# A mixture-of-experts layer: one expert body with 13 widths chosen by branches, in place of seven bodies

**Profile.** How to read it: one execution, slowest core, us unless ns; L and a number is a source line. 1 busy time by engine, 2 the same in 40 slices (tenths; PEclk the granted TensorE clock), 3 DMA queues, 4 the chain that set the end, 5 groups by cost and what they waited for, 6 DMA issues and landing times.

```text
span 1256.8 us, 16771 instructions
## 1 busy us (share of the span) xinstructions
PE 1047.8 (83%) x5058; PEld 829.5 (66%) x5059; DVE 683.8 (54%) x1016; ACT 526.4 (42%) x882; POOL 311.5 (25%) x251
## 2 busy tenths in 40 slices
PE   1136789788699539999999999899897996999994
PEld 0022345345356439998999899799786885988883
DVE  6989899899854313334333333345454343334553
ACT  5454637737544313333333333344444332333453
POOL 3776728547530420002000200010202002000202
PEclk9998988898899659999999999999998998999997
DMA  4250330221021351116112721343634235111721
GB/s 185 101 161 34 127 120 34 67 73 62 0 102 68 125 181 67 67 67 148 69 67 86 180 85 67 114 107 132 193 126 142 77 123 143 67 67 67 195 83 20
DMA packets 63420, 125.53 MB, mean 100 GB/s; under 512 B 4726, under 2 KB 4762, under 8 KB 63384
## 3 DMA queue, kind: packets, MB, share of 16 engines
q1 hardware_dynamic: 54728, 107.91, 24.7%
q0 software_dynamic: 8656, 17.13, 6.7%
HBM read 93.04 MB, written 35.22 MB: 102 GB/s over the span
## 4 chain that ended last, share of the span: by engine, by line
PE 57%; issue 4%; ACT 1%; POOL 0%; DVE 0%; DVEq 0%; ACTq 0%; POOLq 0%
PE ps_h L1112 10%; PE ps_h L1113 9%; PE ps_h L1114 9%; PE ps_y L1123 9%; PE ps_y L1124 9%; PE ps_y L1125 9%; PE ps_t L1086 1%; POOL out_dram L1065 0%; ACT xh L1222 0%; ACT y L1229 0%; ACT w1h L1194 0%; DVE w1l L1245 0%; DVEq L1167 0%; DVE hl L1284 0%; ACTq L1167 0%
## 5 line engine op out<-in xcount | busy, mean ns | idle before, releaser
L1112 PE MATMUL ps_h<-xh,w1h 128*128 128x320 f32 (+3 forms) x768 | 251.1, 327 | 39.6 <-issue 37.7
L1113 PE MATMUL ps_h<-xl,w1h 128*128 128x320 f32 (+3 forms) x768 | 246.6, 321 | 0.0
L1114 PE MATMUL ps_h<-xh,w1l 128*128 128x320 f32 (+3 forms) x768 | 246.5, 321 | 0.0
L1065 POOL DMA_INDIRECT out_dram<-y,token x40 | 63.1, 1579 | 697.5 <-ACT y L1229 517.1
L1284 DVE SCALAR_TENSOR_TENSOR hl<-ps_h,hh 128x320 fp32r<-128x320 f32 (+1 forms) x192 | 107.0, 558 | 231.6 <-ACT hh L1218 226.8
L1123 PE MATMUL ps_y<-w2h,hh 128*128 128x512 f32 (+1 forms) x528 | 207.0, 392 | 1.0 <-DVE hl L1284 1.0
L1218 ACT ACTIVATE hh<-ps_h 128x320 fp32r<-128x320 f32 (+1 forms) x192 | 94.3, 491 | 269.7 <-PE ps_h L1114 269.5
L1124 PE MATMUL ps_y<-w2h,hl 128*128 128x512 f32 (+1 forms) x528 | 207.0, 392 | 0.0
L1125 PE MATMUL ps_y<-w2l,hh 128*128 128x512 f32 (+1 forms) x528 | 206.2, 391 | 0.0
L1248 DVE TENSOR_TENSOR w2l<-raw,w2h 128x512 fp32r<-128x512 f32 x128 | 88.6, 692 | 196.8 <-ACT w2h L1197 196.8
L1112 PEld LDWEIGHTS ps_h<-xh,w1h 128*128 128x128 f32 x768 | 148.2, 193 | 48.8 <-issue 39.8
(11 more groups left out here) (197 smaller groups left out, 1281.9 us busy)
## 6 DMA issues: line engine op xcount, KB each, us to landing
raw<-in_L_ffn_w_dram SPq DMA_DIRECT2D x64, 1024.0 KB, 7.2
slots<-r_rows SPq DMA_DIRECT2D x8, 1302.5 KB, 15.3
rows<-slots SPq DMA_DIRECT2D x8, 1302.5 KB, 8.9
f_rows<-in_fside_BxSxS_dram SPq DMA_DIRECT2D x5, 1024.0 KB, 5.3
rows<-in_x_dram SPq DMA_DIRECT2D x4, 1024.0 KB, 6.2
out_dram<-x_rows SPq DMA_DIRECT2D x4, 1024.0 KB, 4.7
slots<-r_rows POOLq DMA_DIRECT2D x1, 1302.5 KB, 6.8
rows<-slots SPq DMA_DIRECT2D x5, 260.5 KB, 3.6
```

Source lines behind the costliest of these rows:

```text
L1112: nc.tensor.matmul(o, w1h[:, j, dt, :], xh[:, dt, lo:hi], start=(dt == 0), stop=False)
L1113: nc.tensor.matmul(o, w1h[:, j, dt, :], xl[:, dt, lo:hi], start=False, stop=False)
L1114: last = nc.tensor.matmul(o, w1l[:, j, dt, :], xh[:, dt, lo:hi], start=False, stop=(dt == CT - 1))
```

**Old kernel.**

| | before |
|---|---|
| median time | 1259.64 us |
| the profiled execution's own time, and its span | 1258.88 us, 1256.8 us |
| TensorE busy | 1047.8 us (83%) |
| VectorE, ScalarE busy | 683.8 us (54%), 526.4 us (42%) |
| the experts on TensorE, from the first product to the last | from 465.70 us to 1240 us |
| lengths of the eight experts | about 117, 114, 114, 75, 71, 98, 122, 64 us |
| granted TensorE clock, 583 to 697.5 us (second expert) | 1.00 of 2.4 GHz |
| granted TensorE clock, 811 to 886 us (fourth expert) | 0.95 of 2.4 GHz |
| instruction blocks loaded by the queue q8, whole span | 24 (0.39 MB) |

**Reference program.**

```python
C = math.ceil(CAPACITY_FACTOR * S * K / E)      # 640 slots, 8 experts, top 2 of 2048 tokens
...
pos = jnp.sum((jnp.cumsum(oh, axis=0) - 1) * oh, axis=1)
kept = pos < C
...
dispatched = xr[dispatch_mask.reshape(-1) % S].reshape(E, C, d)
h = jax.nn.relu(jnp.einsum('ecd,edf->ecf', dispatched, w1))     # w1: 8 x 512 x 2048
expert_out = jnp.einsum('ecf,efd->ecd', h, w2)                  # w2: 8 x 2048 x 512
...
out = jnp.einsum('ks,ksm->sm', combine_weights, rerouted)
```

**Patch.** The diff takes the branch by width out of the expert's outer level. There is one body; each `up` chooses among 13 widths (256, 288, ... 640) by a tree of branches, each `down` leaves out the slot tiles 2, 3 and 4 by one branch each where the count does not reach them, and takes full tiles of 128 slots. The first `up` of an expert and the last `down` of its loop are placed anew, so that each stands once or twice in the text; the order of the products is otherwise the same. Transposes keep their place, with an empty choice in turn 7.

```diff
@@ -989,7 +989,7 @@
 
     WIDE = 512
     HALF = CAP // 2
-    CLASSES = range(2 * P, CAP + 1, P // 2)
+    WIDTHS = range(2 * P, CAP + 1, P // 4)
     TURN_FROM = 2
 
     def weights(sp, e, c, parity):
@@ -1089,7 +1089,10 @@
         def turn_one_of(e, q, first, last):
 
             if last == first + 1:
-                turn(e, first)
+                if first < ST:
+                    turn(e, first)
+                else:
+                    pe.nop(nofuse=True)
                 return
             middle = (first + last) // 2
             with pe.If(q < TURN_FROM + middle):
@@ -1097,71 +1100,77 @@
             with pe.Else():
                 turn_one_of(e, q, middle, last)
 
-        def up(hidden, j, n, first=False):
-            wide = n > WIDE
+        def up(hidden, j, count):
+
+            def products(n):
+                wide = n > WIDE
+                for k in range(2 if wide else 1):
+                    if wide:
+                        pe.wait_ge(s_hl, 2 * hidden + (k + 1))
+                    else:
+                        pe.wait_ge(s_hl, 2 * hidden)
+                    bank, lo, hi = hidden_part(wide, j, k)
+                    hi = min(hi, n)
+                    o = ps_h[:, bank, 0:hi - lo]
+                    for dt in range(CT):
+                        nc.tensor.matmul(o, w1h[:, j, dt, :], xh[:, dt, lo:hi], start=(dt == 0), stop=False)
+                        nc.tensor.matmul(o, w1h[:, j, dt, :], xl[:, dt, lo:hi], start=False, stop=False)
+                        last = nc.tensor.matmul(o, w1l[:, j, dt, :], xh[:, dt, lo:hi], start=False, stop=(dt == CT - 1))
+                    last.then_inc(s_h, 1 if wide else 2)
+
+            def choose(widths):
+                if len(widths) == 1:
+                    products(widths[0])
+                    return
+                middle = (len(widths) - 1) // 2
+                with pe.If(count < widths[middle] + 1):
+                    choose(widths[:middle + 1])
+                with pe.Else():
+                    choose(widths[middle + 1:])
             pe.wait_ge(s_wl1, hidden + 1)
-            for k in range(2 if wide else 1):
-                if wide:
-                    pe.wait_ge(s_hl, 2 * hidden + (k + 1))
-                else:
-                    pe.wait_ge(s_hl, 2 * hidden + (2 if first else 0))
-                bank, lo, hi = hidden_part(wide, j, k)
-                hi = min(hi, n)
-                o = ps_h[:, bank, 0:hi - lo]
-                for dt in range(CT):
-                    nc.tensor.matmul(o, w1h[:, j, dt, :], xh[:, dt, lo:hi], start=(dt == 0), stop=False)
-                    nc.tensor.matmul(o, w1h[:, j, dt, :], xl[:, dt, lo:hi], start=False, stop=False)
-                    last = nc.tensor.matmul(o, w1l[:, j, dt, :], xh[:, dt, lo:hi], start=False, stop=(dt == CT - 1))
-                last.then_inc(s_h, 1 if wide else 2)
-
-        def down(hidden, j, n, first=False, last=False):
+            choose(WIDTHS)
+
+        def down(hidden, j, count, first=False, last=False):
+            def slot_tile(i):
+                tok = slice(i * P, (i + 1) * P)
+                nc.tensor.matmul(ps_y[:, i, :], hh[:, j, tok], w2h[:, j], start=first, stop=False)
+                nc.tensor.matmul(ps_y[:, i, :], hl[:, j, tok], w2h[:, j], start=False, stop=False)
+                return nc.tensor.matmul(ps_y[:, i, :], hh[:, j, tok], w2l[:, j], start=False, stop=last)
+
             pe.wait_ge(s_wl2, hidden + 1)
             pe.wait_ge(s_hl, 2 * hidden + 4)
-            for i in range(-(-n // P)):
-                m = min(P, n - i * P)
-                tok = slice(i * P, i * P + m)
-                nc.tensor.matmul(ps_y[0:m, i, :], hh[:, j, tok], w2h[:, j], start=first, stop=False)
-                nc.tensor.matmul(ps_y[0:m, i, :], hl[:, j, tok], w2h[:, j], start=False, stop=False)
-                done = nc.tensor.matmul(ps_y[0:m, i, :], hh[:, j, tok], w2l[:, j], start=False, stop=last)
-            done.then_inc(s_f, 1)
+            for i in range(2, ST):
+                with pe.If(count > i * P):
+                    slot_tile(i)
+            slot_tile(0)
+            slot_tile(1).then_inc(s_f, 1)
 
         pe.sem_inc(s_f, 2)
         for i in range(ST):
             first_turn(i)
         with pe.Fori(0, NE) as e:
             count = pe.value_load(counts[0:1, bass.ds(e, 1)], min_val=1, max_val=CAP)
-
-            def body(n):
-                pe.wait_ge(s_cur_h, e + 1)
-                pe.wait_ge(s_cur_l, e + 1)
-                up(e * FT, 0, n, first=True)
-                with pe.Fori(0, FT // 2) as q:
-                    at = e * FT + q * 2
-                    up(at + 1, 1, n)
-                    with pe.If(q < 1):
-                        pe.wait_ge(s_ya, e + 1)
-                        pe.wait_ge(s_yv, e + 1)
-                        down(at, 0, n, first=True)
-                    with pe.Else():
-                        down(at, 0, n)
-                    with pe.If(q < FT // 2 - 1):
-                        with pe.If(q > TURN_FROM - 1):
-                            turn_one_of(e, q, 0, ST)
-                        up(at + 2, 0, n)
-                        down(at + 1, 1, n)
-                    with pe.Else():
-                        down(at + 1, 1, n, last=True)
-
-            def choose(classes):
-                if len(classes) == 1:
-                    body(classes[0])
-                    return
-                middle = (len(classes) - 1) // 2
-                with pe.If(count < classes[middle] + 1):
-                    choose(classes[:middle + 1])
+            pe.wait_ge(s_cur_h, e + 1)
+            pe.wait_ge(s_cur_l, e + 1)
+            pe.wait_ge(s_hl, 2 * FT * e + 2)
+            pe.nop(nofuse=True)
+            with pe.Fori(0, FT // 2) as q:
+                at = e * FT + q * 2
+                up(at, 0, count)
+                with pe.If(q > 0):
+                    down(at - 1, 1, count)
+                up(at + 1, 1, count)
+                with pe.If(q < 1):
+                    pe.wait_ge(s_ya, e + 1)
+                    pe.wait_ge(s_yv, e + 1)
+                    down(at, 0, count, first=True)
                 with pe.Else():
-                    choose(classes[middle + 1:])
-            choose(CLASSES)
+                    down(at, 0, count)
+                with pe.If(q < TURN_FROM):
+                    pe.nop(nofuse=True)
+                with pe.Else():
+                    turn_one_of(e, q, 0, ST + 1)
+            down(e * FT + (FT - 1), 1, count, last=True)
 
     def by_width(eng, e, body):
         count = eng.value_load(counts[0:1, bass.ds(e, 1)], min_val=1, max_val=CAP)
```

**Outcome.** Run time went down by 3.0%.

| | before | after |
|---|---|---|
| median time | 1259.14 us (4 runs, 1255.48 to 1259.96) | 1220.86 us (4 runs, 1219.78 to 1221.1) |
| ratio to before | 1 | 0.970, 95% interval 0.968 to 0.972 |
| span of the profiled execution | 1256.8 us | 1219.0 us |
| idle of TensorE before first and second products of the experts | 39.6 + 1.0 us | 14.3 + 2.5 us |
| instruction blocks loaded by q8: whole span / from 440 us on | 24 / 18 | 10 / 4 |

The account below looks back on a forecast made before the run. The prediction took the kernel's second half as bound by TensorE, pausing between experts. Savings of 19 (pauses), 8 (half clock) and 5 (widths) sum to 32 us off 1259.64: 1228 us, 8 times in 10 between 1213 and 1250.

Parts of the forecast that it names:

- The pauses: Changes of expert on TensorE: issue pauses fall from 37.7 to some 15 us, plus about 1 us per boundary; about 19 us saved.
- How code stays loaded: Pauses between experts of different classes, 4.09 to 10.40 us, are code loaded at the first touch of a class's body.
- The half clock: Behind each pause about 15 products run at half clock, 2.2 us; four pauses fewer give 8 us.
- The widths: Experts' first products: 32 columns fewer save 2 to 2.5 us an expert; about half of five experts narrow, 5 us.
- The branches: Choices of width inside the one body: expected to be hidden because TensorE's queue is fed ahead.
- The way to the other side: Longer expert loop does not stay loaded; 64 turns each wait about 3.5 us: near 1430 us, or 1290; slower 0.14.

**Why the prediction was right, and where it was not.**

The main cause of the gain is that TensorE no longer waits for its own program. Its "issue" pauses among the experts fell from 37.7 to 9.7 us, and 10 instruction blocks were loaded instead of 24. Two runs show that this is the cause and not the finer widths: with one body and the old 7 widths the kernel took 1221.39 us, the same as with 13 widths (1220.86 us), and the old kernel with its two unused bodies left out, which runs exactly the same products, took 1231.38 us against 1258.47 us. The other way round, one more body took 1314.15 us. (The kernels with five and with eight bodies ran once each; the seven runs of the kernel before on one chip lie between 1256.29 and 1261.75 us.) The trace shows the wait itself: in the kernel before, one branch at each of four changes of expert took 4.98 to 7.17 us, and with one body, behind the entry, no choice of a width took over 0.22 us.

The forecast was 1228 us, and 1220.86 us were measured. The saving by fewer pauses was forecast for a reason that is in part wrong, as the second point says, and the three booked terms (19, 8 and 5 us) measured 23.8, 6.4 and 7.5 us. That the sum came this close is partly luck.

- *The pauses.* The prediction let 15 us of pauses and 1 us for each boundary remain and booked 19 us. Measured: idle before the experts' products fell from 40.6 to 16.8 us, 23.8 us. The direction was right; the remainder was mis-sized, since only the entry still waits for code: 9.24 us, against 11.65 us before, with one branch of 5.88 us in it.
- *How code stays loaded.* The prediction read the pauses as the first touch of each body, loaded once. This step failed. With an eighth body added, the second expert paused 20.11 us, with eight blocks loaded around the pause, to run the body that had just run, while the fifth ran a body never touched before without a pause and without a block. With the two unused bodies left out, three of the four first touches behind the entry had no "issue" pause. Already in the kernel before, two blocks were loaded as the eighth expert began the body that the fifth had run; its pause was 1.03 us, though the prediction gave every change of class 4.09 us or more. What counts is how much text there is, that is, how many products stand in the experts' program: with the bodies, up to 592 products it stayed nearly whole, at 776 it partly did, at 868 it did not. In all these runs a longer text is also a longer way to jump; the two are not told apart.
- *The half clock.* 8 us were booked, from about 15 products at half clock (1.2 GHz) behind each pause. With one body and the old widths, the same products of the four experts concerned kept TensorE busy for 331.8 us instead of 338.2 us, and their granted clock was 1.00 instead of 0.95 to 0.98: 6.4 us.
- *The widths.* 5 us were booked and three experts did get a narrower step. Their products took 7.5 us less than with 7 widths in one body. Some 1.5 us of it went into longer waits at the ends of the experts, which leaves 5.9 us from the third expert to the eighth. But the longer text of 13 widths pauses 9.24 us at the entry and that of 7 widths 3.71 us. The prediction left this cost out; in the total the widths are worth nothing that can be measured.
- *The sum.* 23.8 us of idle, 6.4 us of half clock and 7.5 us of narrower products are 37.7 us; the span fell by 37.8 us.
- *The branches.* Hidden, as forecast: one more before each first product, 128 in all, left the loop turns as they were and the time at 1222.33 us, 1.5 us above the changed kernel, where their own durations sum to 21.6 us. The change as a whole raised the compares on TensorE's sequencer from 476 to 1370, with the turn at 640 slots at 14.33 us before and after. The Trainium skill ("Advanced Engine Details and Errata", section "Control Flow Timing") gives about 108 ns for a compare-and-branch; the trace has the added ones at 169 ns each, so here the measurement decides.
- *The way to the other side.* The fear that the loop would not stay loaded was real, and priced far too low. At 488 products it does not happen; with 25 widths and 872 products the kernel took 2279.27 us, where the prediction named 1430 us. It assumed one block a turn; in six of the eight experts a turn loaded nine to ten. The other two, at 272 and 320 slots, ran nearly all their turns without a block.

The Trainium skill ("Runtime: NRT & Kernel Launch", section "Instruction fetch mechanics") describes each engine's instruction memory as a FIFO filled in blocks of 16 KiB, and gives 128 KiB, 2048 instructions, for TensorE. The trace agrees on the block: 10 packets are 0.16 MB. On the size, two instructions for each product would fill that memory at 1024 products, less the waits and branches, an estimate from that page of the Trainium skill; the runs break between 776 and 868. The same section of the Trainium skill says that a taken branch to a target outside the current window of two pages forces a fetch; here the measurement decides, and in the kernel before the way from the second expert back to the loop's head and again into the last of seven bodies loaded no block and cost 0.94 us. That this text is more than two blocks long shows at its entry, where five were loaded from 455 to 480 us.

What stays open: why seven bodies load 18 blocks from 440 us on although they still fit well enough for the first three experts, why with 25 widths the expert at 336 slots loads 71 blocks and the one at 320 loads 3, and by what rule blocks are replaced. That unused bodies among the used ones cost time is shown; whether by being loaded in passing or by their place alone, no run tells.

**What to carry to other kernels.**

Treat the length of an engine's program as a resource. A body copied for each size looks free in the busy time, and shows as "issue" idle behind far jumps and as packets of the instruction queue; count those before adding a variant, and take out variants that no input takes. Look also for single branches of several us on TensorE's sequencer: they are the waits for code. A small choice inside one loop body, hidden behind queued products, was cheaper here than one large choice outside, as long as the loop stayed loaded. Before splitting a size more finely, weigh the narrower work against its text: 13 widths won nothing over 7, and 25 nearly doubled the time.

**What the runs showed of the hardware that was not expected.**

- The cost of text is a cliff. With the bodies, between 776 and 868 products the blocks loaded from 440 us on rose from 18 to 44, and the time by 56 us; in the one-body form between 488 and 872 products from 4 to 475 blocks, and by 1058 us.
- The wait has the size of a branch rather than of a block. A choice of a width or body takes 0.07 to 0.22 us where its code is loaded, and with the bodies took 3.3 to 7.6 us where it waited: one branch of 6.73 us with one block in its time, one of 7.17 us with two. Four in a row lie behind the pause of 20.11 us.
- Two ways through one loop can differ sharply. With 25 widths, experts at 336 slots and more loaded 71 to 80 blocks each, those at 272 and 320 slots two and three.
- Code that is never run still costs: two unused bodies (184 products of text) were worth 27 us, in a single execution.
